# V folded into G = X^T K, Q kept token-major, and Wk loaded in column halves

### Which function is being tuned?

```python
x0 = x; s = layernorm(x)                      # no gain or bias
q, k, v = s@Wq + bq, s@Wk + bk, s@Wv + bv
Q, K = elu(q) + 1, elu(k) + 1
KV = einsum('shd,shm->hdm', K, v)             # per head, over all tokens
Z  = 1 / (einsum('shd,hd->sh', Q, K.sum(tokens)) + 1e-6)
o  = einsum('shd,hdm,sh->shm', Q, KV, Z)
y1 = layer_norm(s + o@Wo + bo, g1, be1)
y2 = layer_norm(y1 + gelu(y1@W1 + b1)@W2 + b2, g2, be2)
x  = x0 + y2
out = x + layernorm(x)@W.T + pooled(layernorm(x))@disha
```

### What does the change do?

G = X^T K (1024 x 1024, X the normalised tile) is summed over tokens instead of K^T V. Chunk 0 of G stays in two PSUM banks; the seven others take turns in two more, each summing up to 7 tiles before VectorE adds it to a float32 copy in SBUF. After the last tile G is multiplied by Wv once. Q is projected token-major; the last six tiles' Q (from tile QD = 26) is projected in the passage, its bias added by a matmul. Denominators of pairs from 1 on are products and row sums on VectorE (of pair 0 the product is GpSimd's), taken before Q is turned, by TensorE for pairs 0 and 1 and by DMA for the others. Wk is loaded in two column halves, Wq follows it, Wv comes after the last K projection. W1's first quarter and nine tiles of W2 are loaded later than before. The addition of be2 to x moves from VectorE to GpSimd and is done in place, in three buffers in place of two and a staging buffer; from tile 6 on the normalisation moves from VectorE to ScalarE. The core of the diff:

```diff
+        xbuf = [VF(W, D), VF(W + 4096, D), VF(W + 8192, D)]
         kacc = VF(W + 12288, D)
-        xbst = VF(W + 16384, D)
+        ztmp = chunks(kacc)
+        zf = VF(W + 16384, D)
...
+        def g_steps(t):
+            return 2 * NR + 2 * (t - 5)
+        def g_from(c, t):
+            r = c - 1
+            if t < 5 + r + 1:
+                return 4
+            k = (t - 1 - 5 - r) // NR
+            return 5 + r + NR * k
...
+                if t >= 11:
+                    sy.wait_ge(s_xk[t % 3], 16 * ((t - 8) // 3 + 1))
                 elif t >= 8:
-                    sy.wait_ge(s_x01[t - 8], 16)
-                sy.dma_start(x_buf(t)[:, :], x_d[t * P:(t + 1) * P, :]).then_inc(x_sem(t), 16)
+                    sy.wait_ge(s_xk[t % 3], 16)
+                sy.dma_start(x_buf(t)[:, :], x_d[t * P:(t + 1) * P, :]
+                             ).then_inc(s_x[t] if t < 8 else s_xr[t % 3], 16)
 
             def x_keep(t):
                 sy.wait_ge(a_xb, t + 1)
-                if t >= 8:
-                    sy.dma_start(xb_d[t], xbst[:, :]).then_inc(s_xbst, 16)
-                else:
-                    sy.dma_start(xb_d[t], x_buf(t)[:, :]
-                                 ).then_inc(s_x01[t] if t < 2 else s_xeo, 16)
+                sy.dma_start(xb_d[t], x_buf(t)[:, :]
+                             ).then_inc(s_xeo if 3 <= t < 8 else s_xk[t % 3], 16)
...
+            def x_be2(t):
+                src_done(gp, t)
+                gp.tensor_tensor(x_buf(t)[:, :], x_buf(t)[:, :], be2b[:, :],
+                                 ALU.add).then_inc(a_xb, 1)
...
+            for h in range(2):
+                for w in range(NCH):
+                    gp.dma_start(wk_v[:, w, h * HALF:(h + 1) * HALF],
+                                 wk_d[w * P:(w + 1) * P, h * HALF:(h + 1) * HALF]
+                                 ).then_inc((s_wkq, s_wkv)[h][w], 16)
             for w in range(NCH):
-                gp.dma_start(wk_v[:, w, :], wk_d[w * P:(w + 1) * P, :]).then_inc(s_wk[w], 16)
-            for w in range(NCH):
...
+            def src_norm_a(t):
+                sc.wait_ge(a_nm, t + 1)
+                x_done(sc, t)
+                if t >= 10:
+                    sc.wait_ge(g_mm, g_steps(t - 2))
+                if t >= 16:
+                    turned(sc, t - 10)
+                sc.activation(xr[t % 10][:, :], x_buf(t)[:, :], AF.Identity,
+                              bias=nm0c[:, t:t + 1], scale=r0c[:, t:t + 1]).then_inc(a_srt, 1)
...
+            for t in range(5, T):
+                if t + 3 < T:
+                    rstd(t + 3)
                 k_exp(t)
...
+                if t <= QD:
+                    q_store(t - 1)
+                if t < QD:
+                    q_exp(t)
+                if t + 3 < T:
+                    src_norm_a(t + 3)
...
+            def q_in(t):
+                v.wait_ge(a_q, t + 1)
+                if t >= 1:
+                    v.wait_ge(a_qt, t)
+                v.tensor_tensor(zq[:, :], psS[:, :], bq1b[:, :], ALU.add).then_inc(a_qz, 1)
+            def q_out(t):
+                v.wait_ge(a_qe, t + 1)
+                if t >= 2:
+                    v.wait_ge(s_qst[t % 2], 16 * (t // 2))
+                v.scalar_tensor_tensor(qst[t % 2][:, :], eq[:, :], 1.0, zq[:, :], ALU.min,
+                                       ALU.max).then_inc(a_qt, 1)
+            def g_first(c, h):
+                e = NR * h + c - 1
+                v.wait_ge(g_mm, e + 1)
+                v.tensor_copy(gacc[c, h], ybank[2 + e % 2]).then_inc(g_ev, 1)
+            def g_add(t, h):
+                c = (t - 5) % NR + 1
+                e = g_steps(t) + h
+                v.wait_ge(g_mm, e + 1)
+                v.wait_ge(g_ev, max(2 * NR, e - 13))
+                v.tensor_tensor(gacc[c, h], ybank[2 + e % 2], gacc[c, h], ALU.add
...
+            for t in range(5, T):
                 if t + 3 < T:
                     stats(t + 3)
...
+                k_in(t)
+                g_add(t, 0)
+                if t + 3 < T:
+                    nm(t + 3)
+                k_out(t)
+                if t < QD:
+                    q_in(t)
+                g_add(t, 1)
+                if t < QD:
+                    q_out(t)
...
+        def g_block(te, bank, c, h, lo, hi, start, stop):
+            for t in range(lo, hi):
+                ii = te.matmul(bank, xr[t % 10][:, c * P:(c + 1) * P],
+                               kr[t % 8][:, h * HALF:(h + 1) * HALF],
+                               start=(start and t == lo), stop=(stop and t == hi - 1))
+            return ii
+        def g_rot(te, e, c, h, lo, hi):
+            if e >= 2:
+                te.wait_ge(g_ev, e - 1)
+            g_block(te, ybank[2 + e % 2], c, h, lo, hi, True, True).then_inc(g_mm, 1)
...
+            te.wait_ge(h_kb, 4)
+            g_block(te, rbank[0], 0, 0, 0, 4, True, False)
+            for c in range(1, 4):
+                g_rot(te, c - 1, c, 0, 0, 4)
...
+            for t in range(5):
+                q_proj(t)
             for t in range(5, T):
...
+                c = (t - 5) % NR + 1
+                lo = g_from(c, t)
+                k_proj(t)
+                k_done(te, t - 1)
+                g_rot(te, g_steps(t), c, 0, lo, t)
+                if t < QD:
+                    q_proj(t)
+                for h in range(2):
+                    g_block(te, rbank[h], 0, h, t - 1, t, False, False)
+                g_rot(te, g_steps(t) + 1, c, 1, lo, t)
...
+        def q_turn(sy, j, sub):
+            sy.wait_ge(b_qh, 2 * j + sub + 1)
+            sy.wait_ge(b_at, 4 * j)
+            sy.dma_start_transpose(qs[:, sub, :, :], q_tile(j, sub)[:, :]).then_inc(s_tq[sub], 16)
+        def q_scale(v, j, sub):
+            n, q = 2 * j + sub + 1, q_tile(j, sub)
+            v.wait_ge(s_q[sub], 16 * (j + 1))
+            if j == 0:
+                v.wait_ge(f_pr, n)
+                v.tensor_reduce(dn[sub][:, :], heads(zf), AX.X, ALU.add).then_inc(b_de, 1)
+            else:
+                v.wait_ge(f_kc, 1)
+                for h in range(2):
+                    lo, m = h * HALF, 4 * (j - 1) + 2 * sub + h + 1
+                    v.wait_ge(b_de, m + 1)
+                    v.tensor_tensor(qp[:, :], q[:, lo:lo + HALF], ksr[:, lo:lo + HALF],
+                                    ALU.mult).then_inc(b_pr, 1)
+                    v.wait_ge(b_pr, m)
+                    v.tensor_reduce(dn[sub][:, 8 * h:8 * h + 8], heads(qp), AX.X, ALU.add
+                                    ).then_inc(b_de, 1)
+            v.wait_ge(b_de, n if j == 0 else 2 * n - 2)
+            v.tensor_scalar(dn[sub][:, :], dn[sub][:, :], EPS_Z, None, ALU.add).then_inc(b_dp, 1)
+            v.wait_ge(b_dp, n)
+            v.reciprocal(dn[sub][:, :], dn[sub][:, :]).then_inc(b_rc, 1)
             v.wait_ge(b_rc, n)
-            q_hat(v, j, k, ring(j, k), b_qh)
+            z = bass.AP(dn[sub].tensor, dn[sub].offset, [list(dn[sub].ap[0]), [1, H], [0, DH]])
+            v.tensor_tensor(heads(q), heads(q), z, ALU.mult).then_inc(b_qh, 1)
...
+            gp.wait_ge(a_k, T - 4)
+            for w in range(NCH):
+                gp.dma_start(wv_v[:, w, :], wv_d[w * P:(w + 1) * P, :]).then_inc(s_wkv[w], 16)
...
+            def g_last(f):
+                c, h = f % NCH, f // NCH
+                v.wait_ge(g_ev, E0 + f // 2)
+                if c == 0:
+                    v.wait_ge(f_rm, h + 1)
+                    v.tensor_copy(gb[f], rbank[h]).then_inc(f_re, 1)
+                    return
+                e = E0 + NR * h + c - 1
+                v.wait_ge(g_mm, e + 1)
+                v.tensor_tensor(gb[f], ybank[2 + e % 2], gacc[c, h], ALU.add).then_inc(g_ev, 1)
...
+            def late_load(k):
+                if k == 4 or k >= 9:
+                    c = NW2 if k == 4 else NW2 + k - 8
+                    gp.dma_start(w2_v[c][:, :], w2_d[c * P:(c + 1) * P, :]
+                                 ).then_inc(s_w2t[c - NW2], 16)
+                else:
+                    w = k if k < 4 else k - 1
+                    gp.dma_start(w1_v[3][:, w, :],
+                                 w1_d[w * P:(w + 1) * P, 3 * D:4 * D]).then_inc(s_w1[3], 16)
...
+            def d_proj(n):
+                t, h = QD + n // 2, n % 2
+                if n == 0:
+                    te.wait_ge(a_qz, QD)
+                    te.wait_ge(d_hl, 3)
+                elif n < 3:
+                    te.wait_ge(g_ev, E0 + 2 * NR)
+                else:
+                    te.wait_ge(d_e, n - 2)
+                te.matmul(d_bank(n), onesb[:, :], bqhl[:, h * HALF:(h + 1) * HALF], start=True,
+                          stop=False)
+                for w in range(NCH):
+                    ii = te.matmul(d_bank(n), srcT[t % 6][:, w, :],
+                                   wq_v[:, w, h * HALF:(h + 1) * HALF], start=False,
+                                   stop=(w == NCH - 1))
+                ii.then_inc(d_q, 1)
...
+            def g_end(f):
+                c, h = f % NCH, f // NCH
```

(206 more changed lines are left out.)

934 lines of the change are left out of this document (380 added, 554 removed).

### What did one profiled run look like?

How to read it: one execution, slowest core, us unless ns; L and a number is a source line. 1 busy time by engine, 2 the same in 40 slices (tenths; PEclk the granted TensorE clock), 3 DMA queues, 4 the chain that set the end, 5 groups by cost and what they waited for, 6 DMA issues and landing times.

```text
span 1519.1 us, 26470 instructions; the slowest of 8 cores (1517.9 to 1519.9 us)
## 1 busy us (share of the span) xinstructions
PE 1479.1 (97%) x9066; PEld 887.2 (58%) x9240; DVE 980.7 (65%) x1084; ACT 517.6 (34%) x927; POOL 411.6 (27%) x400
## 2 busy tenths in 40 slices
PE   5999999999999999999999999999999999999998
PEld 2444444444566666666666666666666666666664
DVE  4676666667777757675857566576767585766245
ACT  2444444446532323232332323232323333232222
POOL 3223333332464222312222222222132222222110
PEclk9999999999999999999999999999999999999999
DMA  9979899989873222213142213222222223132221
GB/s 192 198 185 208 185 210 172 210 173 213 157 142 91 84 54 73 77 49 91 49 90 54 80 49 77 57 84 62 65 81 55 81 56 91 50 77 55 58 57 56
DMA packets 141024, 157.52 MB, mean 104 GB/s; under 512 B 94688, under 2 KB 102880, under 8 KB 140896
## 3 DMA queue, kind: packets, MB, share of 16 engines
q1 hardware_dynamic: 119568, 123.06, 29.7%
q0 software_dynamic: 14112, 25.70, 12.8%
q10 hardware_dynamic: 7216, 7.08, 1.4%
HBM read 117.53 MB, written 41.94 MB: 105 GB/s over the span
## 4 chain that ended last, share of the span: by engine, by line
PE 92%; DVE 2%; DMA 2%; issue 2%; ACT 1%; POOL 1%; DVEq 0%; ACTq 0%; POOLq 0%
PE psH L1424 29%; PE psY L1402 27%; PE psY L617 13%; PE psS L716 7%; PE psS L899 7%; PE psS L588 6%; DMA arena<-Wv 2%; PE psH L596 1%; DVE arena L827 1%; PE psS L806 1%; PE psY L1625 1%; POOL arena L360 0%; DVE arena L1034 0%; ACT arena L381 0%; POOL arena L362 0%
## 5 line engine op out<-in xcount | busy, mean ns | idle before, releaser
L1424 PE MATMUL psH<-arena 128*128 128x256 bf16 x4096 | 530.8, 273 | 1.0 <-DVE arena L1106 1.0
L1402 PE MATMUL psY<-arena 128*128 128x512 bf16 x1880 | 494.2, 379 | 8.4 <-ACT arena L1319 1.7
L1319 ACT ACTIVATE arena<-psH,arena 128x256 bf16<-128x256 f32 x512 | 242.9, 475 | 751.3 <-PE psH L1424 749.4
L1424 PEld LDWEIGHTS psH<-arena 128*128 128x128 bf16 x4096 | 400.6, 98 | 143.4 <-issue 1.2
L1402 PEld LDWEIGHTS psY<-arena 128*128 128x128 bf16 x2000 | 195.5, 98 | 129.9 <-issue 3.5
L827 DVE RECIPROCAL arena<-arena 128x512 f32<-128x512 f32 x60 | 200.8, 3346 | 55.6 <-ACT arena L817 55.6
L617 PE MATMUL psY<-arena 128*128 128x512 bf16 x917 | 208.7, 379 | 2.1 <-DVE arena L518 0.7
L617 PEld LDWEIGHTS psY<-arena 128*128 128x128 bf16 x944 | 91.0, 98 | 105.2 <-issue 1.1
L768 POOL TENSOR_TENSOR arena<-arena 128x1024 f32<-128x1024 f32 x32 | 68.0, 2127 | 226.2 <-ACT arena L763 116.7
L711 POOL TENSOR_TENSOR arena<-arena 128x1024 f32<-128x1024 f32 x32 | 68.2, 2132 | 213.1 <-ACT arena L706 213.1
L337 POOL TENSOR_TENSOR arena<-arena 128x1024 f32<-128x1024 f32 x29 | 67.6, 2332 | 201.4 <-DVE arena L524 201.0
(11 more groups left out here) (139 smaller groups left out, 1293.7 us busy)
## 6 DMA issues: line engine op xcount, KB each, us to landing
arena<-x SPq DMA_DIRECT2D x64, 512.0 KB, 5.9
xb_s<-arena SPq DMA_DIRECT2D x32, 512.0 KB, 6.2
arena<-W POOLq DMA_DIRECT2D x64, 256.0 KB, 6.7
arena<-xb_s SPq DMA_DIRECT2D x32, 512.0 KB, 3.8
out<-arena SPq DMA_DIRECT2D x31, 512.0 KB, 2.9
arena<-qt_s SPq DMA_DIRECT2D x16, 512.0 KB, 3.8
qt_s<-arena ACTq DMA_DIRECT2D x26, 256.0 KB, 7.6
arena<-WfT SPq DMA_DIRECT2D x16, 256.0 KB, 5.2
```

The source lines that it names most:

```text
L1319: sc.activation(h_buf(n)[:, :], hbank[n % 2], AF.Gelu, bias=b1c[:, c:c + 1]).then_inc(b_g, 1)
L1402: ii = te.matmul(ybank[k], h_buf(n)[:, (k // 2) * P:(k // 2 + 1) * P], w2_v[c][:, (k % 2) * HALF:(k % 2 + 1) * HALF], start=(c == 0), stop ...
L1424: ii = te.matmul(hbank[n % 2], w1_v[c // NCH][:, w, (c % NCH) * P:(c % NCH + 1) * P], x1T[i % 2][:, w, :], start=(w == 0), stop=(w == NCH ...
```

### What were the times without the change?

| | before |
|---|---|
| median of 3 runs (lowest, highest) | 1522.72 us (1521.64, 1771.11) |
| the profiled execution's own time | 1521.47 us |
| its span on the core shown | 1519.1 us |
| TensorE matmuls busy | 1479.1 us (97%) |
| VectorE busy | 980.7 us (65%), of it reciprocals 200.8 us |
| ScalarE busy | 517.6 us (34%) |
| GpSimd busy | 411.6 us (27%) |
| granted TensorE clock, mean per core | 0.999 to 1.0 |
| chain that ended last | PE 92%, DVE 2%, DMA 2%, issue 2% |

### What was predicted before the run?

TensorE was taken to bound the kernel wherever the change acts. 1522.7 - 20 (matmuls) - 4 (start) + 5 (x buffers) + 2 (passage) gave about 1505 us, 1493 to 1524 in 8 of 10.

### What happened to the run time?

Run time went up by 4.0%.

| | before | after |
|---|---|---|
| median, measured together | 1522.18 us | 1582.80 us |
| lowest, highest of 4 runs | 1521.18, 1771.11 | 1581.21, 1584.33 |
| ratio after to before | | 1.040, 95% interval 1.038 to 1.042 |
| span of the core on the page | 1519.1 us | 1579.6 us |
| spans of the eight cores | 1517.9 to 1519.9 us | 1567.7 to 1579.6 us |

A forecast was written before the change was run, and what follows sets the result against it.

The forecast's parts named there:

- The work removed: TensorE: K^T V sums and denominator matmuls go, Wv, bias matmuls and transposes come; net 20 us less.
- The start: First 46 us: G needs no further weights and fills part of TensorE's 20.3 us idle; 4 us gained.
- About 5 us lost: Stage A: x stored and reloaded through three buffers, 21 to 22 us per two tiles against 2 x 10.35 us of matmuls.
- The passage: Passage to the MLP: new serial steps (G's evacuations, Wv, q transposes) cost about 2 us.
- the way to slower: x loop gives 1.5 us per tile over twenty tiles, late W1/W2 stall first MLP stage 25 us; slower by over 2%: 0.04.

### Why was the prediction wrong?

The prediction was 1505 us, 1493 to 1524, the same or a little faster; the kernel took 1582.8 us. Main cause: the change ties TensorE in four stretches (the start, the loop of stage A, the passage to the MLP and the second MLP stage) to serial chains through VectorE, ScalarE, GpSimd and the DMA queues, where before it ran with few gaps. Its matmuls are 20 us less, but on the cores whose records are complete its idle time rose to 84 to 88 us (29 to 31 before), and its busy time, 1488 to 1489 us before, is still 1484 to 1488 us, so that 15 to 19 us more go to matmuls at the lower clock. Six alterations of order and place, with the arithmetic on TensorE kept, brought 47.6 of the 60.6 us back (1582.8 to 1535.2 us); one of them also leaves out most of GpSimd's addition of be2 for the first six tiles, which is right only because be2 is zero here.

- The work removed: right. The K^T V sums and the denominator matmuls, less what G needs, were put at 20 us, and the matmuls counted at 0.216 us per 512 columns are 20 us less. From the third MLP stage to the end the time fell from 991 to 980 us. The loop of stage A has 38 us less of matmuls, of which 23 were lost again.
- The start, put at a gain of 4 us: this step failed, and it is the largest miss. The K projection of tile 5, where the loop begins, starts at 103 us in place of 68; 9 of the 35 are Q projections that now stand earlier, 26 are lost. It was argued that G could fill some of the 20.3 us for which TensorE idles in the first 46. TensorE still idles there (21.0 us on the slowest core, 19.2 on core 2), 13.2 us of it for the norms of the first two tiles, which G doesn't touch; before, it waited only 3.3 us for Wv. And behind the 46 us there are 18.7 us of new waits that stood in no term, most of them 3.8 for the norm of tile 4, which VectorE makes behind seven copies of G, 5.4 for ScalarE's copy of that turned tile, and 8.6 for VectorE to take Q from its only pair of banks. GpSimd's additions made some of VectorE's instructions beside them three times as long (2.61 us in place of 0.81). With the norm moved forward and GpSimd quiet the kernel took 1572.6 us, 10 less; with the norm moved forward, and GpSimd's additions moved beside other instructions, 1585.5 us; with a second pair of banks for Q alone 1583.1 us.
- "About 5 us lost" in the loop of three x buffers: the mechanism was right, the term too small. 23 us were lost on the slowest core, 17 to 23 on the six with complete records, and with five buffers the kernel took 1567.8 us, 15 less. The turn of 21 to 22 us was reckoned from median times, 6.2 us for the store and 5.9 for the reload. Turns differ: of two in a row one took 24.3 us (store 8.1, reload 5.6), the next 20.8 (6.3 and 3.9), against 20.7 us of matmuls, and the loss comes in few steps of 12 to 16 us among many of 10.4. The mean of a turn does not show it.
- The passage, "about 2 us": too small. It went from 37 to 71 us, 21 of them moved matmuls and 13 lost, while the DMA engines are full (share 1.05) with Wv and W1. TensorE waits there for chains that end in a store of Q (7.6 us) and in small instructions of GpSimd, which stand behind loads that it takes 9.8 us to go on issuing. With these instructions moved ahead of the loads, in the run with all other alterations, the kernel took 5 us less. No run takes the late weights out of this stretch, so what they cost in all is not shown.
- The second MLP stage was in no term. The late loads of W1 and W2 were named as the way to slower, as a stall of TensorE for weights; what came was TensorE waiting 14.2 us for a transpose of Q that was queued behind loads of the final weight. With the transpose moved forward in the queue alone the kernel took 1568.1 us, 15 less.
- The clock was in no term. With 20 us less work TensorE was busy for 1489.2 us before and 1488.3 after on core 5, so some 19 us went to matmuls at the lower clock. It is not a cause of its own here: on core 0 the granted clock rose from 0.981 to 0.993 when waits were taken away.
- The way to slower that was named ended near 1555 us, still 28 below the result: the range was too narrow for a kernel with this many new waits.

What stays open: the best run is still 13 us above the kernel before. On its core 0 TensorE loses 12 us more than before up to the K projection of tile 6 (at 97 us; 110 in the change, 73 before), 6 in the rest of the loop, 9 in the passage (67 us in place of 37) and 6 in the first two MLP stages, against the 20 us of work saved. None of these was taken apart further.

### What carries over to other kernels?

When TensorE is busy all the time, a change that removes matmuls is worth their time only if every new hand-over keeps it so: go along each engine's program order and each DMA queue and ask what now stands in front of the next thing that TensorE waits for. Reckon a buffer loop as a whole (store, reload, and the instructions in program order between) against the matmul work of as many tiles as there are buffers less one, with DMA times of the crowded stretch. Take the spread of these times and not only their median: a slow turn costs TensorE its excess, and what a fast one saves is not paid back. And reckon a gap with what the clock takes behind it.

### What was not expected of the hardware?

- Seven VectorE instructions on one element per partition took 8.46 us beside GpSimd additions of 128x1024, and 0.94 us without; four of them each ended with one of GpSimd's additions. A norm of 128x1024 took 2.61 us in place of 0.81. In the loop of stage A, where the same two engines work on, none of this was seen: VectorE's 73 instructions of the same operation there (on 1 or 1024 elements per partition) took at most 1.23 us, but only 21 of them ran beside an addition of GpSimd at all, 20 for at most 0.12 us and one for 0.47.
- GpSimd stood still for 11.6 us between two DMA issues of 0.5 us each, while the DMA engines were full (share 1.08); an instruction of 0.3 us behind them waited as long. What held the issue is not shown.
- The eight cores agree within 2.0 us in the kernel before and differ by 11.9 us after (1567.7 to 1579.6 us), with granted clocks from 0.981 to 0.987. The spread is there when stage A ends, at 366 to 376 us.
